# A transformer block on eight cores: 48 of the row transposes move from TensorE to DMA

## The diff under test

- The second sequence's rows of the first norm go in plain row order to a DRAM buffer (`xnd`, now S x D), and come back as four DMA transposes of 512 rows, issued by SyncE. TensorE's transposes, VectorE's copies and the staging buffer are gone.
- The attention rows for the output projection of both sequences come from DRAM by a DMA transpose straight into `pl`, three rows ahead, instead of a plain load, TensorE's transposes and a copy. The remaining transposes (first norm of sequence 0, all of the second norm) stay on TensorE.
- The normalized rows of sequence 1 rotate through four buffers instead of two.
- The 32 casts of w1 are issued one each 11 attention steps, not three each 32 steps; the w2 loads one each three steps, not each two.
- The x rows of the projection are loaded three ahead, not two, with one more buffer.
- In the feed-forward stage the spare PSUM bank joins the ring for the projection and the output.
- The last output row is stored in two halves by SyncE, each after its own sum, and not whole by GpSimd.

```diff
+        self.obank.free.extend(self.fbank.free)
+        self.fbank = Slots([])
...
             for tt in tts:
                 yield [("ap1", tt)]
...
                 if late is not None:
-                    self.small.append(("tr1", late))
-                    yield []
+                    yield [("tr1", late)]
                 late = tt
...
-    def proj_rows(self, s, tt):
-        items = [self.transposes(("trp", s, tt))]
-        return items + [("pl", s, tt + 3)] if tt + 3 < NTT else items
...
     def proj_task(self, s, ahead, banks):
-        yield self.proj_rows(s, 0)
         done = None
         for tt in range(NTT):
-            if tt + 1 < NTT:
-                yield self.proj_rows(s, tt + 1)
             for nb in range(2):
                 unit = ("proj", s, tt, nb)
                 self.open_bank(unit, banks)
                 for dc in range(NDC - 1):
                     items = [("projm", unit, dc)]
+                    if nb == 0 and dc == 0 and tt + 3 < NTT:
+                        items.append(("pl", s, tt + 3))
...
-        self.second = [(8 * GDS + 3, self.proj_task(0, 2, self.fbank))]
+        self.second = [(8 * GDS + 3, self.proj_task(0, 3, self.fbank))]
...
-                self.xring.free = [(k, u) for k, u in self.xring.free if k < 4]
+                self.xring.free = [(k, u) for k, u in self.xring.free if k < 4] + [(8, None)]
...
-        if m == 0 and 1 <= g <= 11:
-            pre += [("cast_w1", hm) for hm in range(3 * g - 3, min(3 * g, NHM))]
+        if d >= GDS and (d - GDS) % 11 == 0 and (d - GDS) // 11 < NHM:
+            pre.append(("cast_w1", (d - GDS) // 11))
...
-        if self.over and d % 2 == 0 and self.w2n < NHM:
+        if self.over and d % 3 == 0 and self.w2n < NHM:
...
-        proj1 = Lane(0, NHP * 16, [(self.proj_task(1, 2, self.obank), 272)])
+        proj1 = Lane(0, NHP * 16, [(self.proj_task(1, 3, self.obank), 257)])
...
             def proj_matmul(unit, dc):
...
-                    e.wait_ge(*evacuated(("trp", s, tt)))
+                    n = 16 * s + tt
+                    e.wait_ge(sem[f"pl{i}"], 16 * (n // 4 + 1))
...
                 elif kind == "tr1":
                     tt = a[1]
-                    e.wait_ge(sem["tr1_v"], tt + 1)
-                    engine.dma_start(out=xnd[tt // 4, :, :, tt % 4 * 128:tt % 4 * 128 + 128],
-                                     in_=stg[:, tt % 2, :, :]).then_inc(sem[f"stg{tt % 2}"], 16)
+                    e.wait_ge(sem["ap1_v"], tt + 1)
+                    engine.dma_start(out=xnd[tt * 128:(tt + 1) * 128, :], in_=rowbuf[plan.row[a]]
+                                     ).then_inc(row_moved(("ap1", tt))[0], 16)
+                elif kind == "load_xn":
+                    tb = a[1]
+                    for tt in range(4 * tb, 4 * tb + 4):
+                        e.wait_ge(*row_moved(("ap1", tt)))
+                    e.wait_ge(sem["qk_mm"], ix[("qk", NPAIR - 1, 0, tb)] + 1)
+                    e.wait_ge(sem["v_mm"], 2 * NTT)
+                    engine.dma_start_transpose(xn[:, :, tb * 512:(tb + 1) * 512], xnd[tb * 512:(tb + 1) * 512, :]
+                                               ).then_inc(sem[f"xn{tb}"], 16)
                 elif kind == "pl":
...
-                    if n >= 3:
-                        e.wait_ge(sem["trp_mm"], n - 2)
-                    engine.dma_start(out=arow[:, n % 3, :], in_=attd[s, tt * 128:(tt + 1) * 128, :]
-                                     ).then_inc(sem[f"pl{n % 3}"], 16)
+                    if n >= 4:
+                        e.wait_ge(sem["proj_mm"], 2 * (n - 4) + 2)
+                    engine.dma_start_transpose(pl[:, n % 4, :, :], attd[s, tt * 128:(tt + 1) * 128, :]
+                                               ).then_inc(sem[f"pl{n % 4}"], 16)
+                elif kind == "w2" and a[1:3] == (NB - 1, 3):
+                    _, b, tt, nb = a
+                    row = 3 * TB + tt * 128
+                    cols = slice(nb * 512, (nb + 1) * 512)
+                    k = plan.slot[("xr", b, tt)]
+                    e.wait_ge(sem["res_v"], ix[a] + 1)
+                    engine.dma_start(out=out[1, row:row + 128, cols], in_=xslot[k][:, cols]).then_inc(sem["olast"], 16)
```

More of the change, by code:

```diff
@@ L139, in now @@
     def now(self, item):
-        if item[0] in ("gn", "gd", "tr1", "tr2"):
+        if item[0] in ("gn", "gd", "tr2"):
             self.open_bank(item, self.fbank)
@@ L428, in att_step @@
         if d == 8 * GDS:
-            for items in self.proj_ahead(0, 2):
+            for items in self.proj_ahead(0, 3):
                 pre += items
@@ L449, in between @@
         yield ("tail", NG * NQB - 1)
-        for items in self.proj_ahead(1, 2):
+        for items in self.proj_ahead(1, 3):
             yield from items
@@ L476, in w2_half @@
             if nb == 1:
-                self.number(f"os{self.slot[('xr', b, tt)]}", ("out", b, tt))
+                if (b, tt) != (NB - 1, 3):
+                    self.number(f"os{self.slot[('xr', b, tt)]}", ("out", b, tt))
                 self.pring.give(self.slot[("xr", b, tt)], ("out", b, tt))
@@ L527, in ffn_step @@
             keep = [(i, u) for i, u in self.xring.free if i < 3]
-            self.xmore_user = [u for i, u in self.xring.free if i == 3][0]
+            self.xmore_users = [u for i, u in self.xring.free if i in (3, 8)]
             self.lring.free, self.pring.free = keep[:1], keep[1:]
@@ L548 @@
 SEMS = ("ident bqin bvin later wv wqk0 wqk1 xn0 xn1 xn2 xn3 w1cast w2in b2in "
-        "att_st0 att_st1 att_st2 att_st3 pl0 pl1 pl2 stg0 stg1 "
+        "att_st0 att_st1 att_st2 att_st3 pl0 pl1 pl2 pl3 rt0 rt1 rt2 rt3 "
         "w1in0 w1in1 w1in2 w1in3 w1in4 "
-        "xl0 xl1 xl2 xl3 xl4 xl5 xl6 xl7 xs0 xs1 xs2 xs3 os0 os1 os2 os3 xq0 xq1 xq2 xk0 xk1 xk2 xk3 xk4 xk5 xk6 xk7 bpin trp_a xadd_v "
-        "tr0_mm tr1_mm tr2_mm trp_mm qk_mm v_mm gn_mm gd_mm sc_mm pv_mm proj_mm w1_mm w2_mm "
+        "xl0 xl1 xl2 xl3 xl4 xl5 xl6 xl7 xl8 xs0 xs1 xs2 xs3 xs8 os0 os1 os2 os3 xq0 xq1 xq2 olast xk0 xk1 xk2 xk3 xk4 xk5 xk6 xk7 bpin xadd_v "
+        "tr0_mm tr2_mm qk_mm v_mm gn_mm gd_mm sc_mm pv_mm proj_mm w1_mm w2_mm "
         "sqrt_a ap0_a ap2_a tr0_a qk_a exp_a n16_a gelu_a "
-        "chain_v const_v ones_v st0_v rs0_v st1_v rs1_v ap1_v ap2_v tr1_v tr2_v trp_v qk_v sq_v v_v gm_v gmb_v gg_v gb_v "
+        "chain_v const_v ones_v st0_v rs0_v st1_v rs1_v ap1_v ap2_v tr2_v qk_v sq_v v_v gm_v gmb_v gg_v gb_v "
         "rec_v att_v proj_v x1_v st2_v rs2_v b1_v b2_v nf_v u_v act_v t32_v res_v").split()
@@ L578, in build @@
     attd = dram("attd", [NSEQ, S, D], BF16, "Internal")
-    xnd = dram("xnd", [4, 128, NDC, TB], BF16, "Internal")
+    xnd = dram("xnd", [S, D], BF16, "Internal")
     w1d = dram("w1d", [NHM, 128, NDC * 128], BF16, "Internal")
@@ L620, in build @@
         sq = sb("sq", [128, 4, 512], BF16, esA)
-        stg = sb("stg", [128, 2, NDC, 128], BF16, esA)
+        xnmore = sb("xnmore", [128, 2, 1024], BF16, esA)
         vt1 = sb("vt1", [128, NTT, 8 * 65], BF16, esA)
@@ L627, in build @@
         rc = sb("rc", [128, 2, 4], F32, esA)
-        arow = sb("arow", [128, 3, 1024], BF16, esA)
+        sb("space1", [128, 1024], BF16, esA)
+        xplus = sb("xplus", [128, 1024], F32, esA)
         bpbc = sb("bpbc", [128, 1024], F32, esA)
@@ L649, in build @@
         esB.close()
-        xslot = [xin[:, i, :] for i in range(3)] + [xmore[:]] + [xext[:, i, :] for i in range(4)]
+        xslot = [xin[:, i, :] for i in range(3)] + [xmore[:]] + [xext[:, i, :] for i in range(4)] + [xplus[:]]
+        rowbuf = [xntm[:, 0, :], xntm[:, 1, :], xnmore[:, 0, :], xnmore[:, 1, :]]
         NROW = {"xa": 0, "xb": 16}
@@ L662, in evacuated @@
                 return sem["qk_v"], ix[unit] + 1 - 8
-            if kind == "trp" and unit[1] == 1:
-                return sem["trp_a"], unit[2] + 1
-            return sem[{"tr1": "tr1_v", "tr2": "tr2_v", "trp": "trp_v", "v": "v_v", "gn": "gm_v", "gd": "gg_v", "proj": "proj_v",
+            return sem[{"tr2": "tr2_v", "v": "v_v", "gn": "gm_v", "gd": "gg_v", "proj": "proj_v",
                         "w2": "t32_v"}[kind]], ix[unit] + 1
@@ L782, in item @@
                 if kind == "tr0":
-                    row_transposes(a, xntm[:, plan.row[a], :], (sem["ap0_a"], a[1] + 1), sem["tr0_mm"])
-                elif kind == "tr1":
-                    row_transposes(a, xntm[:, plan.row[a], :], (sem["ap1_v"], a[1] + 1), sem["tr1_mm"])
+                    row_transposes(a, rowbuf[plan.row[a]], (sem["ap0_a"], a[1] + 1), sem["tr0_mm"])
                 elif kind == "tr2":
@@ L788, in item @@
                     if b < 2:
-                        row_transposes(a, xntm[:, plan.row[a], :], (sem["ap2_v"], 4 * b + i + 1), sem["tr2_mm"])
+                        row_transposes(a, rowbuf[plan.row[a]], (sem["ap2_v"], 4 * b + i + 1), sem["tr2_mm"])
                     else:
[L791 to L794, removed]
```

(41 more changed lines are left out.)

## The computation

```python
# x: 16 sequences x 2048 rows x 1024, float32; two sequences per core
def block(x):
    h = layernorm(x)                                  # (x - mean) / sqrt(var + 1e-5)
    q, k, v = split(h @ w_qkv + b_qkv)                # 16 heads of 64
    a = softmax(q @ k.T * 64 ** -0.5) @ v             # per head, over 2048 keys
    x = x + (a @ w_proj + b_proj)
    h = layernorm(x)
    u = round8(h @ w1 + b1)                           # 1024 -> 4096, multiples of 2^-8
    g = round8(piecewise_linear_gelu(u))              # 33 breakpoints on [-4, 4]
    return x + round8(g @ w2 + b2)                    # 4096 -> 1024
```

## Where the time went without the edit

| what | value |
|---|---|
| measured time, median of 3 | 2112.05 us (2111.65 to 2113.29) |
| the profiled execution's own time | 2102.03 us |
| its span on the slowest core | 2100.5 us (the cores: 2091.1 to 2100.5) |
| TensorE matmul busy | 2006.2 us, 96% |
| ScalarE busy | 1548.8 us, 74% |
| VectorE busy | 1252.6 us, 60% |
| granted TensorE clock, mean | 0.993 to 0.996 over the cores |
| attention rows loaded for the projection (arow) | 32 of 256 KB, median 4.2 us to landing |
| transposed rows of the second sequence stored (xnd) | 16 of 256 KB, median 3.3 us |
| and loaded back (xn) | 4 of 1024 KB, median 7.5 us |

### One profiled run, no edit

How to read it: one execution, slowest core, us unless ns; L and a number is a source line. 1 busy time by engine, 2 the same in 40 slices (tenths; PEclk the granted TensorE clock), 3 DMA queues, 4 the chain that set the end, 5 groups by cost and what they waited for, 6 DMA issues and landing times.

```text
span 2100.5 us, 50113 instructions; the slowest of 8 cores (2091.1 to 2100.5 us)
## 1 busy us (share of the span) xinstructions
PE 2006.2 (96%) x19344; PEld 1051.7 (50%) x19344; DVE 1252.6 (60%) x2120; ACT 1548.8 (74%) x1624; POOL 233.3 (11%) x338
## 2 busy tenths in 40 slices
PE   4999999999999999999888999999999999999998
PEld 2455555555555555555554444444444444444443
DVE  4455545432332333444552888888888888888871
ACT  4699999999999999999997555555454545454430
POOL 0111211121111111111230000000000000000000
PEclk9999999999999999999999999999999999999999
DMA  8844544452532133323884873444454445353322
GB/s 221 138 87 99 115 90 75 75 111 26 89 36 25 22 37 49 83 61 104 218 213 109 254 230 126 136 136 126 147 163 137 154 137 176 126 185 115 112 73 73
DMA packets 172856, 246.05 MB, mean 117 GB/s; under 512 B 94416, under 2 KB 98512, under 8 KB 172624
## 3 DMA queue, kind: packets, MB, share of 16 engines
q1 hardware_dynamic: 76688, 147.35, 23.2%
q0 software_dynamic: 95936, 95.50, 22.8%
HBM read 219.77 MB, written 62.91 MB: 135 GB/s over the span
## 4 chain that ended last, share of the span: by engine, by line
PE 72%; ACT 13%; issue 11%; DVE 2%; DMA 2%; SPq 0%; DVEq 0%; ACTq 0%; POOLq 0%
PE ps L862 21%; PE ps L873 20%; ACT PT L1236 13%; PE ps L826 8%; PE ps L845 7%; PE ps L730 6%; PE ps L744 5%; PE ps L758 4%; PE ps L717 1%; DMA xin<-x 1%; PE ps L769 0%; DMA x1s<-xin 0%; DMA b2bc<-b 0%; ACT xn L1202 0%; ACT xntm L1230 0%
## 5 line engine op out<-in xcount | busy, mean ns | idle before, releaser
L1236 ACT ACTIVATE PT<-ps,gb 128x1024 bf16<-128x1024 f32 x1024 | 1031.7, 1250 | 21.4 <-PE ps L826 20.8
L862 PE MATMUL ps<-xn,w1s 128*128 128x512 bf16 x2048 | 773.6, 379 | 0.0
L873 PE MATMUL ps<-w2b,gbuf 128*128 128x512 bf16 x2048 | 732.1, 379 | 0.7 <-DVE gbuf L1143 0.7
L1245 ACT ACTIVATE n<-ps,b1t 128x512 int16<-128x512 f32 x256 | 175.6, 686 | 386.9 <-PE ps L862 375.7
L826 PE MATMUL ps<-qp,kp 64*128 64x256 bf16 x4096 | 315.5, 272 | 39.4 <-ACT PT L1236 35.4
L845 PE MATMUL ps<-vt,PT 128*128 128x65 bf16 x8192 | 342.3, 194 | 7.4 <-issue 6.6
L845 PEld LDWEIGHTS ps<-vt,PT 128*128 128x128 bf16 x8192 | 280.6, 98 | 116.3 <-issue 116.3
L873 PEld LDWEIGHTS ps<-w2b,gbuf 128*128 128x128 bf16 x2048 | 200.3, 98 | 239.7 <-issue 1.6
L862 PEld LDWEIGHTS ps<-xn,w1s 128*128 128x128 bf16 x2048 | 200.4, 98 | 237.4 <-issue 0.8
L826 PEld LDWEIGHTS ps<-qp,kp 64*128 64x128 bf16 x4096 | 165.9, 94 | 238.0 <-issue 229.5
L730 PE MATMUL ps<-xn,wqk 128*128 128x512 bf16 x1024 | 265.5, 384 | 7.3 <-ACT xn L1202 3.9
(11 more groups left out here) (99 smaller groups left out, 1210.6 us busy)
## 6 DMA issues: line engine op xcount, KB each, us to landing
w1s<-w1d SPq DMA_DIRECT2D x256, 256.0 KB, 3.3
xin<-x1s SPq DMA_DIRECT2D x60, 512.0 KB, 4.5
xin<-x1s POOLq DMA_DIRECT2D x32, 512.0 KB, 5.5
out<-xin POOLq DMA_DIRECT2D x32, 512.0 KB, 3.4
xin<-x SPq DMA_DIRECT2D x23, 512.0 KB, 5.1
x1s<-xin POOLq DMA_DIRECT2D x23, 512.0 KB, 5.6
xext<-x SPq DMA_DIRECT2D x16, 512.0 KB, 6.2
wqk<-wqkv POOLq DMA_DIRECT2D x32, 256.0 KB, 6.7
```

The source lines that it names most:

```text
L862: ins = engine.matmul(ps[:, 2 * (k % 2) + h, :], w1s[:, i % 5, dc, :], xn2[:, b % 2, dc, :], start=(dc == 0), stop=(dc == NDC - 1))
L873: ins = engine.matmul(ps[:, plan.bank[unit], :], gbuf[b % 2][:, hm, tt * 128:(tt + 1) * 128], w2b[:, hm, nb * 512:(nb + 1) * 512], start=( ...
L1236: engine.activation(PT[:, n % 6, :].rearrange("q (h n) -> q h n", h=2), ps[:, 2 * sl:2 * sl + 2, :], AF.Exp, bias=gb[:, g:g + 1], scale=SC ...
L1245: engine.activation(n16[:, k % 3, h * 512:(h + 1) * 512], ps[:, 2 * (k % 2) + h, :], AF.Identity, bias=b1t[:, hm:hm + 1], scale=1.0).then_ ...
```

## Timing with the edit

Change in run time: +0.97%.

The change made the kernel about 1% slower. Two executions took 2135.44 and 2133.45 us, four of the kernel before 2111.09 to 2113.29 us; the ratio is 1.0097, with a 95% interval from 1.0054 to 1.014. Executions in which the cores of one die (0 to 3, or 4 to 7) were granted a lower clock throughout are left out here (2220.56 and 2335.17 us of the changed kernel), and so are such cores in the experiments, which therefore are read on cores 0 to 3. The profiled execution took 2135.44 us and spans 2133.9 us on its slowest core, core 4 (the cores: 2121.6 to 2133.9).

A forecast was written before the change was run, and what follows sets the result against it. ScalarE's exponentials were taken to bound attention and TensorE the feed-forward stage. The terms -8 - 1.3 - 2 + 1 - 2.5 gave about -13 us, so 2099.5 us, range 2090 to 2110.

The forecast's parts named there:

- spaced w1 casts and a third row ahead: Spaced casts and a third row loaded ahead touch waits that are almost empty; no time was put on them.
- the danger: Slow DMA transposes bring projection rows and 1 MB blocks late, TensorE waits, exponentials starve: about 2125 us; slower 0.12.
- The TensorE term: Feed-forward stage: transposes of the second sequence's 16 projection rows leave TensorE, saving 9.8 us, perhaps 8 since neighbours overlap.
- a wait at the start: Start of the second sequence's projection: the wait for ScalarE's copy goes, saving 1.30 us.
- The attention term: Attention: 32 rows' 19.5 us return only as 2 us less ScalarE idle time; 1 us back for the clock.
- The tail term: End of the kernel: storing the last row in halves over SyncE, the first sent early, saves about 2.5 us.

## Looking back

### Why the prediction was wrong

**The main cause.** The kernel became about 22 us slower (2133.45 and 2135.44 us against 2111.09 to 2113.29), first of all through a side line of the change, which gives the PSUM bank of the second norm's transposes to the output matmuls. The feed-forward stage works in 8 blocks of 512 rows, numbered from 0, with 16 steps each. With one bank instead of two, one transpose in each of the blocks 3 to 6 waits for VectorE's copy of the one before: that copy started 10.8 us after its transpose already in the kernel before, and the next transpose came 7.4 us after it. On core 5 the waits are about 4.4 us each, 17.3 together, and the four blocks took 28.6 us more (478.2 against 449.6); the other 11.3 us are TensorE at its 1.2 GHz level behind each wait, where matmuls started 0.43 us apart instead of 0.215. The mean over eight cores is 23.7 us more. With only that bank withheld from the old kernel the four blocks rose from 449.5 to 476.7 us, and the median core of cores 0 to 3 from 2096.4 to 2122.4 us. With only the two lines about the bank removed from the changed kernel the four blocks fell from 470.9 to 449.6 us, what they take in the old kernel, and that median core from 2124.8 to 2102.4 us.

**The failed step.** The prediction had no term for the bank. It took the feed-forward stage, 759.29 of 760 us busy, as a place where less TensorE work can only save time. A stage that is that full pays for every wait that is added, and the diff's first lines halved the buffers of an edge between TensorE and VectorE. The profile before held the warning: the second transpose ran at 1537.71 us and the first was copied only at 1541.19.

**The second step that failed** was that spaced w1 casts and a third row ahead touch waits that are almost empty; the slower w2 loads were not named at all and so stood at nothing. Slowing them from one each two steps to one each three left ten of the 32 to be issued after attention (core 4, from 1135 to 1164 us), beside the attention rows' DMA transposes. There SyncE was held up to 12.73 us in the issue of a single transpose, with the w1 tiles behind it in order. On core 4 TensorE waited 12.5 us for w1 tiles, and steps 3 to 7 of block 0 took 45.1 us against 30.6; the mean over eight cores is 12.8 us more. With the bank kept apart those steps took 48.2 us on cores 0 to 3, with the w2 loads put back as well 30.4 us, and the median core took 2089.6 us. The old kernel with only the slower w2 loads lost 5 us in those steps (35.4 against 30.2) and took 2098.5 us against 2096.4 in all. The 18 us need both, the late loads and the transposes.

**What was named as the danger.** The prediction's way to the slower side, DMA transposes slower than plain loads and TensorE waiting in order behind them, to about 2125 us, is near the measured time mostly by chance. Its mechanism holds for the smaller part only, and what came late was above all the w1 tiles queued behind the transposes on SyncE, not the attention rows.

**The TensorE term**, about 8 us for the 16 rows of the second sequence, was right in kind and a little large. Eight matmuls of 0.61 us in the profile overlap their neighbours: where nothing disturbs it a step of block 0 fell from 7.33 us (58.6 over eight) to 6.91 (55.3 over eight, with the bank kept apart), 0.41 us a row, 6.6 us over 16 rows. The 1.3 us taken for a wait at the start came back as about 0.8 (10.7 us against 9.9 from the last exponential to step 0).

**The attention term** missed. The 32 other rows were to give 2 us through shorter idle time of ScalarE and take 1 us back through the clock. The last exponential started at 1126.3 us in the mean of eight cores and not at 1123.3, with 1120.0 to 1131.2 against 1118.4 to 1128.2 on the single cores, so this difference alone settles little. The runs with the w2 loads changed show more, as slower w2 loads by themselves make attention end earlier. With these loads at one each three steps the old kernel started its last exponential at 1118.9 us and the changed one, bank kept apart, at 1126.1; with one each two steps it was 1123.9 and 1129.9 (means of cores 0 to 3, one execution each; the changed kernel with its bank moved, which is the same code in attention, had 1123.0). So the rest of the change costs some 4 to 7 us in attention where 1 us of gain was forecast. On one core with early w2 loads TensorE waited 11.4 us for an x row behind a transpose that held SyncE for 13.02 us. From 1000 to 1100 us TensorE's busy time fell from 89.78 to 78.47 us and its clock from 0.98 to 0.95, and ScalarE's busy time from 94.44 to 92.06 (slowest core of each). How the loss divides between the transposes and the clock stays open.

**The tail term** was mis-sized to the good side: 5.8 us and not 2.5. From the end of the last sum to the end of the span it is 2.4 us, it was 8.35; half the bytes are left, and SyncE issues them, not GpSimd. The two were not tried apart.

The Trainium skill, page "Advanced Engine Details and Errata", section "X-Bar Transpose (TRN2)", says that transposing DMAs on this chip are as fast as regular ones. The runs here do not bear that out. A 256 KB transpose landed after a median of 5.6 us where the plain load of the same row took 4.2, and its issue held SyncE for 1.28 us where the plain one took 0.32; the four 1 MB blocks took 12.5 us, issued by SyncE, where a plain load issued by GpSimd took 7.5.

With both side effects removed, the rest of the change is worth about 7 us on the median core (2089.6 against 2096.4), not the 13 that were forecast, and nothing on the slowest of cores 0 to 3 (2101.3 against 2100.2 us). By stages of one execution each, in the mean of cores 0 to 3, the end of the kernel gave 5.6 us, which is the last row's store and no transpose, block 0 gave 5.3 us, and attention took 6.0 us back. The moved transposes, with the spacing of the w1 casts, the third x row and the four row buffers, thus come out about even. These parts were not tried one by one.

### What to carry to other kernels

Read every line of a diff that moves a buffer from one ring to another as a change of its own: count what is left in the ring it leaves, and look in the trace for how far the consumer lags. A stage whose busiest engine is at 99.9% has no slack for a wait of 4 us, and here such a wait was followed by matmuls at half rate on TensorE. A DMA transpose cost its issuing engine more than a plain load did (1.28 against 0.32 us, and up to 12.7 beside other transfers); loads with a deadline should not stand behind it in the same order, and bulk loads should be kept out of its way.

### What the runs showed that was not expected

- The issue of one DMA transpose on SyncE took 1.23 us at the least against 0.32 us for a plain load, and up to 12.7 us when other transfers were many (core 4 of the changed kernel; 15.7 with the bank kept apart).
- Summing the packet records of the kernel after (core 4), the 49,152 packets of 256 bytes on the hardware queue, which are its transposes, took 107.4 us of all 16 engines: 12.6 MB / 107.4 us = 117 GB/s. Its 2 KB packets on the same queue, 35,072 of them, took 223.4 us: 71.8 MB / 223.4 us = 322 GB/s.
- In the window from 1160 to 1200 us core 4 moved 225 GB/s in the changed kernel and 259 in the old one; 5239 of its 7953 packets were under 512 bytes, against 432 of 3967. Core 0 did not move less (259 against 250 GB/s).
- In blocks 3 to 6 every one of the 28 waits of more than 4 us that the one bank caused (cores 4 to 7 of the changed kernel, cores 0 to 3 of the old one with one bank) went with a stretch at the 1.2 GHz level; of the 20 shorter ones, 2.3 to 3.7 us, nine did. The Trainium skill, page "TensorE: Matmul & The Clock Gate", section "Part 1: The HAM clock gate", describes the two levels, 1.2 and 2.4 GHz, and the spacings of 0.43 and 0.215 us agree.
